# Window attention with group norm on one core: the relative-position bias product moves to another place in the first steps

## The chip, the cores and the metric

One core of a Trainium2 chip. The metric is the time of one execution on the device in microseconds (us), median of several runs. Beside the runs there is one profiled execution, whose trace is read here. The engines: TensorE (PE; PEld is its weight load), VectorE (DVE), ScalarE (ACT), GpSimd (POOL), and SyncE (SP), which issues DMAs.

## What is computed

Cut to what matters (B=32 images, 16 windows of 16 tokens each, 96 channels, 3 heads of 32):

```
g = groupnorm(x, 32 groups, eps=1e-5)         # over 16*16 positions and 3 channels
q, k, v = split(g @ Wqkv + bqkv, 3)           # q scaled by 32**-0.5
attn = softmax(q @ k.T + rel_table[REL_IDX])  # per window and head, 16 x 16
out = x + (attn @ v) @ Wm + bm
```

`rel_table[REL_IDX]` is a 16 x 16 table per head, the same for every window.

## The kernel before

The 32 images are cut into 16 chunks of 512 tokens (two images). The kernel runs 20 steps; in step s, chunk s gets its statistics (load, transpose on TensorE, statistics on VectorE, group product on TensorE), chunk s-1 is normalised on ScalarE and multiplied into q, k and v, chunk s-2 gets its scores, maxima and exponentials, chunk s-3 the product with v, chunk s-4 the output product and the residual. Each engine's program is written out by hand as one function per step, and an engine works strictly in its program's order; semaphores tie the engines together. Two windows (32 tokens, a "pair") are treated as one 32 x 32 block, in which the two off-diagonal 16 x 16 quarters are masked.

The bias enters the scores through the product itself: 32 extra rows of the operand `k_bd` hold the masked bias table, and the matching rows of `q_t` hold an identity. The table is made once, by a chain over three engines:

- `bias()` on TensorE (L706) multiplies a one-hot matrix `key_hot` with the windows `rel_win` of the relative table into `ps_bias`. It waits for the load of `rel_win` (issued by SyncE behind the loads of chunk 0 and of the weights and ahead of that of chunk 1) and for the second of GpSimd's constants.
- `copy_bias()` on VectorE (L517) transposes it into one slot of `k_bd`.
- `mask_bias()` on GpSimd (L345, L348) masks the two quarters. It stands in step 0 of GpSimd's program, right behind the power that gives chunk 0's rstd (L387).
- `spread_bias(0)` on VectorE (L527) copies that slot to all 16 pairs of one parity; `spread_bias(1)` does the other parity a step later. `scores` waits for it.

In the first steps TensorE's program is: in step 0, transposes of chunk 0, warm-up products, the group product of chunk 0 (L837), transposes of chunk 1 (L730), two warm-up products; in step 1, q of chunk 0 in two halves (L854), group product of chunk 1, v (L871), the second-head product of k (L799); in step 2, transposes of chunk 2 (L732), scores of chunk 0 (L787), and so on. The bias product stands between the two halves of q:

```
for half, ready in enumerate((xn_head, xn_ready)):
    ...
    if half == 0:
        bias()
```

VectorE in step 0: statistics (L567 to L573), `group_means` (L612), then `first_rstd` (L618 to L622), which waits for GpSimd's power and gives `shift` (L625), for which ScalarE's normalisation of chunk 0 (L455, two halves) waits. In step 1: `channel_stats` of chunk 1, `copy_bias`, `group_means`, `spread_bias(0)`. In step 2: transposes of k (L541, L543), `channel_stats` of chunk 2 (among it L571, which scales four numbers a channel by -1), `scores_less_max` (L588 row maxima, L595), `group_means`, `spread_bias(1)`, the transpose of the exponentials.

From chunk 1 on, GpSimd turns the group means into rstd and shift (L373, L375, L378, L382, L384), for which ScalarE's normalisation waits. In step 1 two memsets follow on that, of `o_t` (L390) and of half of `v_bd` (L392). From step 4 it also adds the residual (L364).

ScalarE in step 2: copies of k's last head (L442), the copy of k's second head (L411), normalisation of chunk 1, the copy of v, the exponential (L481), and the copies of k and q of chunk 1.

Of the kernel before, what the change touches and what calls it, by code (L numbers as in the profile page):

```python
# [43 lines left out]
def build_preact_window_attention(nc, x, w_qkv, b_qkv, w_m, b_m, rel_table, out):  # L44
# [23 lines left out]
    with ExitStack() as ctx:  # L68
# [431 lines left out]
        def _(dve):  # L500
# [13 lines left out]
            def copy_bias():  # L514

                dve.wait_ge(bias_done, 1)
                nc.vector.transpose(k_bd[C:P, 1, 0, :, :].rearrange("q h k -> q (h k)"), ps_bias).then_inc(bias_copied, 1)  # L517

            def spread_bias(par):

                table = k_bd[C:P, :, :, :, :].rearrange("q s n h k -> q s n (h k)")
                if par == 0:
                    dve.wait_ge(bias_masked, 2)
                else:
                    dve.wait_ge(bias_ready, 1)
                first = table[:, 1 - par, 0:1, :]
                nc.vector.tensor_copy(table[:, par, :, :], first.broadcast_to([PAIR, PAIRS, H * PAIR])).then_inc(bias_ready, 1)  # L527

            def k_last_head(st):
                if st.has(-2):  # L530


                    par = (st.s - 2) % 2
                    dve.wait_ge(v_done, st.n(-2))
                    if st.at(2):
                        dve.wait_ge(act_zeroed, 2)
                    if st.after(-4):
                        dve.wait_ge(s_done, st.n(-4))
                    if st.after(-3):
                        dve.wait_ge(k2_copied, st.n(-3))  # L540
                    nc.vector.transpose(k2_t[P // 2:P, :, :], ps_v[P // 2:P, :, 0:D]).then_inc(k2_t_ready, 1)  # L541
                    for j in range(PPB // 2):
                        last = nc.vector.transpose(k_bd[2 * D:C, par, j::PPB, 2, :], ps_v[j * PAIR:(j + 1) * PAIR, :, 0:D])  # L543
                    last.then_inc(k2_ready, 1)
# [61 lines left out]
            def group_means(st):  # L606
                if st.has(0):

                    dve.wait_ge(group_done, st.n(0))
                    if st.after(-1):  # L610
                        dve.wait_ge(norm_ready, st.n(-1))
                    nc.vector.tensor_reduce(group_stats[:, :, :], g_ps, AX_X, ALU.add).then_inc(group_copied, 1)  # L612

            def first_rstd():

                neg_mean = group_stats[:, 0, :]
                dve.wait_ge(group_copied, 1)
                nc.vector.tensor_tensor(mean_sq[:, :], neg_mean, neg_mean, ALU.mult).then_inc(first_rstd_steps, 1)  # L618
                dve.wait_ge(first_rstd_steps, 1)
                nc.vector.tensor_tensor(var[:, :], group_stats[:, 1, :], mean_sq[:, :], ALU.subtract).then_inc(first_rstd_steps, 1)  # L620
                dve.wait_ge(first_rstd_steps, 2)
                nc.vector.tensor_scalar(var_eps[:, :], var[:, :], 0.0, EPS, ALU.max, ALU.add).then_inc(first_rstd_steps, 1)  # L622

                dve.wait_ge(first_rstd_steps, 4)
                nc.vector.tensor_tensor(shift[:, 0, :], neg_mean, rstd[:, 0, :], ALU.mult).then_inc(norm_ready, 1)  # L625

# [29 lines left out]
            def step(st):  # L656
                k_last_head(st)
                if st.at(CHUNKS):
                    spread_v_low(st)
                channel_stats(st)  # L660
                if st.at(1):
                    copy_bias()
                if not st.drains():
                    scores_less_max(st)
                    reciprocals(st)
                    group_means(st)
                    if st.at(1):
                        spread_bias(0)
                    if st.at(0):
                        first_rstd()  # L670
                    if st.at(2):
                        spread_bias(1)
                    normalise(st)
                    transpose_exp(st)
                    if not st.at(CHUNKS):
                        transpose_o(st)
                else:

                    if st.at(CHUNKS + 1):
                        transpose_o(Step(CHUNKS))  # L680
                    reciprocals(st)
                    scores_less_max(st)
                    if st.at(CHUNKS + 1):
                        normalise(st)
                    transpose_exp(st)
                    if st.at(CHUNKS + 2):
                        normalise(st)
                    transpose_o(st)
                    if st.at(STEPS - 1):
                        copy_tail_y(st)  # L690

            run_steps(step)

        @block.tensor
        def _(pe):
# [5 lines left out]
            def bias():  # L701

                pe.wait_ge(rel_loaded, 16)
                pe.wait_ge(pool_consts, 2)
                rel_q = rel_win[:, :, :].rearrange("r y (x h) -> r h (y x)", h=H)
                nc.tensor.matmul(ps_bias.rearrange("k (h w q) -> k h w q", h=H, w=2),  # L706
                                 key_hot[:, :, :, :].rearrange("r w y x -> r (w y x)"),
                                 rel_q.unsqueeze(2).broadcast_to([BASES, H, 2, WIN]), start=True, stop=True,
                                 tile_position=(0, C)).then_inc(bias_done, 1)
# [116 lines left out]
            def group_stats_product(st):  # L826
                if st.has(0):

                    if st.at(0):
                        pe.wait_ge(pool_consts, 3)  # L830
                    pe.wait_ge(stats_ready, st.n(0))
                    if st.after(-1):
                        pe.wait_ge(group_copied, st.n(-1))
                    if st.after(-4):
                        pe.wait_ge(y_copied, st.n(-4))
                    for col in range(0, C, PAIR):
                        last = nc.tensor.matmul(ps_g[col:col + PAIR, :], group_avg[:, col:col + PAIR],  # L837
                                                chan_stats[:, :, :, :].rearrange("c e a i -> c (e a i)"),
                                                start=True, stop=True, tile_position=(0, col))
                    last.then_inc(group_done, 1)  # L840

            def q_product(st):
                if st.has(-1):
                    par = (st.s - 1) % 2

                    if st.after(-2):
                        pe.wait_ge(q_ready, st.n(-2))
                    if st.at(1):
                        pe.wait_ge(weights_loaded, 16 * 4)
                        pe.wait_ge(dve_consts, 5)  # L850
                        for half, ready in enumerate((xn_head, xn_ready)):
                            cols = slice(half * IMG, (half + 1) * IMG)
                            pe.wait_ge(ready, 1)
                            last = nc.tensor.matmul(ps_q[:, cols], w_qkv_sb[:, 0:C + D], xn_t[:, par, cols], start=True, stop=True)  # L854
                            if half == 0:
                                bias()
                        last.then_inc(q_done, 1)
                    else:
                        nc.tensor.matmul(ps_q[:, :], w_qkv_sb[:, 0:C + D], xn_t[:, par, :], start=True, stop=True).then_inc(q_done, 1)  # L859
# [15 lines left out]
            def step(st):  # L875
                if st.at(0):
                    transpose_x(st)
                    keep_warm(5)
                    group_stats_product(st)
                    transpose_x(Step(1))  # L880
                    keep_warm(2)
                elif st.at(1):
                    q_product(st)
                    group_stats_product(st)
                    v_product(st)
                    k_second_head(st)
                elif not st.drains():
                    transpose_x(st)
                    output_product(st)
                    scores(st)  # L890
                    k_second_head(st)
                    exp_v(st)
                    group_stats_product(st)
                    q_product(st)
                    v_product(st)
                else:

                    exp_v(st)
                    scores(st)
                    output_product(st)  # L900

            run_steps(step)


# [21 lines left out]
```

## Time and profile before

| | us |
|---|---|
| runs shown | 106.67, 106.28, 106.17; median 106.28 |
| the profiled execution | 106.29 |
| its span in the trace | 104.6 |
| busy: PE, PEld, DVE, ACT, POOL | 96.1, 76.8, 91.1, 81.8, 43.4 |

The profiled execution's own time contains what lies around the span. The page of the profile gives the busy time of each engine, the chain of work that ended last with its shares by engine, and groups of instructions; the timeline gives instructions in order of time with their duration. The granted TensorE clock is at full speed in all slices of the page. The first 16 us are the part in which chunk 0 and chunk 1 pass through engines that still wait for one another; from about 21 us on the steps follow each other in a fixed pace.

### The profile page before, as it was taken

The page shows a single profiled execution, that of the slowest core. Times are in us where ns is not written, and L with a number is a line of the kernel's source. Part 1 is how long each engine was busy: PE and PEld are TensorE (multiplying, and loading weights), DVE is VectorE, ACT ScalarE, POOL GpSimd, SP SyncE. Part 2 cuts the span into 40 slices and gives each one's busy share as a digit, 9 for nine tenths or more (in the row PEclk, how much of TensorE's full clock was granted, in tenths as well). Part 3 has the DMA queues.
Part 4 walks back from the last instruction along what each step waited for, and adds up shares of the span by engine and source line. Part 5 has one row for each costly group of instructions (what it writes and reads, how often), then busy time and mean ns, then how long its engine had stood idle before and what let it go on. Part 6 is the DMA issues. An engine that isn't in the chain of part 4 may idle for free.

```text
span 104.6 us, 3813 instructions
## 1 busy us (share of the span) xinstructions
PE 96.1 (92%) x1408; PEld 76.8 (73%) x1408; DVE 91.1 (87%) x263; ACT 81.8 (78%) x169; POOL 43.4 (42%) x106
## 2 busy tenths in 40 slices
PE   5978878799999999999999999999999999998990
PEld 4654445778788888888979798888888886866680
DVE  5744899899999999999999999999999999989951
ACT  6954759688797979797979797979797988999530
POOL 6121898150817162635354443536271808030300
PEclk9999999999999999999999999999999999999999
DMA  1660002423253456162445344362635233202034
GB/s 44 165 152 0 0 0 49 110 77 79 64 143 92 106 127 176 39 166 69 114 113 135 81 121 111 77 158 66 152 99 138 62 90 80 79 0 82 3 96 130
DMA packets 19967, 9.53 MB, mean 91 GB/s; under 512 B 18060, under 2 KB 19949, under 8 KB 19949
## 3 DMA queue, kind: packets, MB, share of 16 engines
q1 hardware_dynamic: 19677, 9.19, 35.2%
q8 instruction: 11, 0.18, 0.8%
q10 hardware_dynamic: 272, 0.10, 0.4%
q14 instruction: 7, 0.06, 0.2%
HBM read 3.30 MB, written 3.15 MB: 62 GB/s over the span
## 4 chain that ended last, share of the span: by engine, by line
DVE 57%; PE 14%; issue 14%; ACT 11%; POOL 1%; DVEq 0%; ACTq 0%
DVE chan_parts L567 10%; DVE o_t L653 8%; DVE k_bd L543 7%; DVE shifted L595 7%; DVE row_max L588 7%; DVE o_n L632 5%; DVE k_t L541 4%; PE ps_q L699 3%; ACT v_bd L468 3%; DVE exp_t L644 2%; DVE chan_sq L570 2%; ACT k_bd L494 2%; ACT k_bd L442 2%; DVE chan_stats L571 2%; ACT q_t L495 1%
## 5 line engine op out<-in xcount | busy, mean ns | idle before, releaser
L364 POOL TENSOR_TENSOR y_out<-y_sb,x_in 128x384 f32<-128x384 f32 x14 | 14.0, 999 | 38.3 <-ACT y_sb L432 31.0
L871 PEld LDWEIGHTS ps_v<-w_qkv_sb,xn_t 128*128 128x128 f32 x128 | 16.7, 192 | 7.2 <-issue 7.2
L455 ACT ACTIVATE xn_t<-ps_x,shift,rstd 96x256 f32<-96x256 f32 x31 | 15.7, 555 | 2.0 <-DVE shift L625 1.2
L871 PE MATMUL ps_v<-w_qkv_sb,xn_t 128*128 128x128 f32 x128 | 17.0, 276 | 0.0
L859 PE MATMUL ps_q<-xn_t,w_qkv_sb 128*128 128x512 f32 x30 | 16.9, 645 | 0.0
L799 PE MATMUL ps_ok<-xn_t,w_qkv_sb 128*32 128x512 f32 x32 | 16.7, 605 | 0.1
L481 ACT ACTIVATE expd<-shifted 128x384 f32<-128x384 f32 (+1 forms) x17 | 8.5, 503 | 10.4 <-DVE shifted L595 10.4
L822 PE MATMUL ps_ok<-v_bd,exp_t 128*32 128x132 f32 x360 | 16.6, 277 | 0.0
L787 PE MATMUL ps_s<-k_bd,q_t 128*32 128x96 f32 x496 | 13.5, 248 | 3.0 <-ACT k_bd L442 1.4
L767 PE MATMUL ps_y<-w_m_sb,o_t 128*128 128x96 f32 x112 | 15.2, 279 | 0.2 <-DVE o_t L653 0.2
L787 PEld LDWEIGHTS ps_s<-k_bd,q_t 128*32 128x32 f32 x496 | 10.6, 109 | 5.4 <-issue 5.4
L767 PEld LDWEIGHTS ps_y<-w_m_sb,o_t 128*128 128x128 f32 x112 | 13.6, 191 | 1.0 <-DVE o_t L653 0.4
L822 PEld LDWEIGHTS ps_ok<-v_bd,exp_t 128*32 128x32 f32 x360 | 12.8, 108 | 0.1
L567 DVE BATCH_NORM_STATS2 chan_parts<-ps_x 96x6 f32<-96x256 f32 x31 | 11.8, 418 | 0.7 <-PE ps_x L732 0.2
L382 POOL TENSOR_TENSOR rstd<-var_eps,mhalf_t 96x2 f32<-96x2 f32 x15 | 10.6, 709 | 2.2 <-POOL var_eps L378 2.2
L653 DVE STREAM_TRANSPOSE o_t<-o_n 96x512 f32<-96x512 f32 (+1 forms) x17 | 10.8, 638 | 0.0
L494 ACT COPY k_bd<-ps_q 32x512 f32<-32x512 f32 x16 | 9.3, 579 | 1.8 <-PE ps_q L854 1.4
L543 DVE STREAM_TRANSPOSE k_bd<-ps_v 32x128 f32<-32x128 f32 x32 | 9.9, 309 | 0.7
L632 DVE TENSOR_TENSOR o_n<-ps_ok,o_rcp 96x512 f32<-96x512 f32 x15 | 10.3, 686 | 0.2
L442 ACT COPY k_bd<-k_t 32x128 f32<-32x128 f32 x32 | 9.4, 293 | 1.3 <-DVE k_t L541 0.7
L595 DVE TENSOR_TENSOR shifted<-ps_s,row_max 128x384 f32<-128x384 f32 (+1 forms) x16 | 8.7, 544 | 1.5
L495 ACT ACTIVATE q_t<-ps_q 96x512 f32<-96x512 f32 x16 | 9.5, 592 | 0.2
(97 smaller groups left out, 151.6 us busy)
## 6 DMA issues: line engine op xcount, KB each, us to landing
x_in<-in_x_dram SPq DMA_DIRECT2D x15, 192.0 KB, 2.8
out_dram<-y_out SPq DMA_DIRECT2D x15, 192.0 KB, 2.4
v_bd<-v_sb SPq DMA_DIRECT2D x56, 49.5 KB, 2.0
x_in<-in_x_dram SPq DMA_DIRECT2D x2, 96.0 KB, 2.2
w_qkv_sb<-in_L_conv_Wqkv_dram SPq DMA_DIRECT2D x1, 108.0 KB
out_dram<-y_out ACTq DMA_DIRECT2D x1, 96.0 KB, 1.8
out_dram<-y_out SPq DMA_DIRECT2D x1, 96.0 KB, 1.8
w_m_sb<-in_L_conv_Wm_dram SPq DMA_DIRECT2D x1, 36.0 KB
```

What stands on the lines that cost most here:

```text
L455: last = nc.scalar.activation(dst, src, ACT.Identity, bias=shift[:, par, i:i + 1], scale=rstd[:, par, i:i + 1])
L543: last = nc.vector.transpose(k_bd[2 * D:C, par, j::PPB, 2, :], ps_v[j * PAIR:(j + 1) * PAIR, :, 0:D])
L567: last = nc.vector.bn_stats(chan_parts[:, i, :], st.x_bank(0, i)[0:C, i * IMG:(i + 1) * IMG])
L595: nc.vector.tensor_tensor(shifted[:, rows, :], s_ps[part][:, rows, :], row_max[:, rows].unsqueeze(2).broadcast_to([P, (b1 - b0) * H, PAIR] ...
L632: nc.vector.tensor_tensor(o_n[:, b0:b1, :, :], st.o_ps(-3, part, b0, b1)[:, :, :, 0:D], o_rcp[:, b0:b1, :].unsqueeze(3).broadcast_to([C, b ...
L653: nc.vector.transpose(o_t[0:C, par, b0 * P:b1 * P], o_n[:, b0:b1, :, :].rearrange("c b j d -> c (b j d)")).then_inc(o_ready, 1)
L767: last = nc.tensor.matmul(y_ps[:, b * C:(b + 1) * C], o[:, b, :], w_m_sb[:, :], start=True, stop=True)
L787: last = nc.tensor.matmul(pair_s.rearrange("q h k -> q (h k)"), q_t[:, par, n, :], k_bd[:, par, n, :, :].rearrange("r h k -> r (h k)"), st ...
L799: nc.tensor.matmul(ps_k1, w_qkv_sb[:, C + D:C + 2 * D], xn_t[:, par, :], start=True, stop=True, tile_position=(0, C)).then_inc(k1_done, 1)
L822: last = nc.tensor.matmul(st.o_ps(-3, part, b0, b1)[h * D:(h + 1) * D, b - b0, :, :], exp_t[:, par, b, h, :], v_bd[:, par, :, b, h, :], st ...
L859: nc.tensor.matmul(ps_q[:, :], w_qkv_sb[:, 0:C + D], xn_t[:, par, :], start=True, stop=True).then_inc(q_done, 1)
L871: last = nc.tensor.matmul(ps_v[:, b, :], xn_t[:, par, b * P:(b + 1) * P], w_qkv_sb[:, 2 * C - D:3 * C], start=True, stop=True)
```

## The change

The bias product moves on TensorE from step 1, between the halves of q, to step 0, behind the group product of chunk 0 and ahead of the transposes of chunk 1. Its transpose moves on VectorE from step 1 into `first_rstd`, between `var_eps` and the wait for GpSimd's power. `spread_bias(0)` moves ahead of `group_means` in step 1. GpSimd's program is the same.

```diff
@@ first_rstd (VectorE)
                 nc.vector.tensor_scalar(var_eps[:, :], var[:, :], 0.0, EPS, ALU.max, ALU.add).then_inc(first_rstd_steps, 1)
 
+                copy_bias()
                 dve.wait_ge(first_rstd_steps, 4)
                 nc.vector.tensor_tensor(shift[:, 0, :], neg_mean, rstd[:, 0, :], ALU.mult).then_inc(norm_ready, 1)
@@ step (VectorE)
                 channel_stats(st)
-                if st.at(1):
-                    copy_bias()
                 if not st.drains():
                     scores_less_max(st)
                     reciprocals(st)
-                    group_means(st)
                     if st.at(1):
                         spread_bias(0)
+                    group_means(st)
                     if st.at(0):
                         first_rstd()
@@ q_product (TensorE)
                             last = nc.tensor.matmul(ps_q[:, cols], w_qkv_sb[:, 0:C + D], xn_t[:, par, cols], start=True, stop=True)
-                            if half == 0:
-                                bias()
                         last.then_inc(q_done, 1)
@@ step (TensorE)
                     transpose_x(st)
                     keep_warm(5)
                     group_stats_product(st)
+                    bias()
                     transpose_x(Step(1))
                     keep_warm(2)
```

## Rows read from the trace of the kernel before

**Rows 1.** The page: the chain that ended last, shares by engine.
```profile
DVE 57%; PE 14%; issue 14%; ACT 11%; POOL 1%; DVEq 0%; ACTq 0%
```

**Rows 2.** The chain in order of time: start us, us, what.
```profile
8.97 0.36 PE ps_s L706 x2
9.33 0.63 PE ps_q L854 x2
...
11.22 0.97 PE ps_ok L799 x2
...
13.76 0.65 DVE chan_stats L571
14.43 0.57 DVE row_max L588
...
15.61 0.52 ACT expd L481
```

**Rows 3.** Line L571 over the run: durations in ns, minimum/median/maximum.
```profile
L571 DVE TENSOR_SCALAR chan_stats<-chan_parts x16: 157/158/729, 5.1 to 85.0; 96x4 f32<-96x4 f32 x16
```

**Rows 4.** Timeline around L571: start us, us, engine, line, operation, [idle before <-releaser].
```profile
13.19 0.19 POOL L384 TENSOR_TENSOR shift<-group_stats,rstd 96x2 f32<-96x2 f32 x1
...
13.44 0.95 POOL L390 MEMSET o_t<- 32x1024 f32 x1
...
13.68 0.73 DVE L571 TENSOR_SCALAR chan_stats<-chan_parts 96x4 f32<-96x4 f32 x1
...
14.44 1.42 POOL L392 MEMSET v_bd<- 128x1584 f32 x1
```

**Rows 5.** Timeline, 9 to 12 us: the bias's later steps, and mean_sq.
```profile
9.37 0.29 DVE L517 STREAM_TRANSPOSE k_bd<-ps_s 32x96 f32<-32x96 f32 x1 [0.75 <-PE ps_s L706]
9.81 0.31 POOL L345 TENSOR_SCALAR_AFFINE_SELECT k_bd<-k_bd 32x96 f32<-32x96 f32 x1 [2.44 <-DVE k_bd L517]
...
10.19 0.16 DVE L612 TENSOR_REDUCE group_stats<-ps_y 96x4 f32<-96x8 f32 x1 [0.53 <-PE ps_y L837]
10.27 0.30 POOL L348 TENSOR_SCALAR_AFFINE_SELECT k_bd<-k_bd 32x96 f32<-32x96 f32 x1
10.60 0.96 DVE L527 COPY k_bd<-k_bd 32x1536 f32<-32x1536 f32 x1 [0.24 <-POOL k_bd L348]
10.65 0.96 POOL L373 TENSOR_TENSOR mean_sq<-group_stats 96x2 f32<-96x2 f32 x1
```

**Rows 6.** Timeline of GpSimd in a later step.
```profile
26.15 1.00 POOL L364 TENSOR_TENSOR y_out<-y_sb,x_in 128x384 f32<-128x384 f32 x1 [2.71 <-ACT y_sb L432]
27.11 0.20 POOL L373 TENSOR_TENSOR mean_sq<-group_stats 96x2 f32<-96x2 f32 x1
...
28.93 0.19 POOL L384 TENSOR_TENSOR shift<-group_stats,rstd 96x2 f32<-96x2 f32 x1
```

**Rows 7.** Timeline, 5 to 9 us: where product and transpose go.
```profile
5.72 1.30 PE L730 MATMUL ps_x<-ident,x_in 128*96 128x128 f32 x8
...
6.43 0.16 DVE L622 TENSOR_SCALAR var_eps<-var 96x2 f32<-96x2 f32 x1
6.67 0.70 POOL L387 TENSOR_TENSOR rstd<-var_eps,mhalf_t 96x2 f32<-96x2 f32 x1 [3.58 <-DVE var_eps L622]
...
7.41 0.16 DVE L625 TENSOR_TENSOR shift<-group_stats,rstd 96x2 f32<-96x2 f32 x1 [0.82 <-POOL rstd L387]
7.48 0.75 DVE L567 BATCH_NORM_STATS2 chan_parts<-ps_x 96x6 f32<-96x256 f32 x2
...
8.06 0.55 ACT L455 ACTIVATE xn_t<-ps_v,shift,rstd 96x256 f32<-96x256 f32 x1
...
8.46 0.16 DVE L573 SCALAR_TENSOR_TENSOR chan_stats<-chan_parts,chan_sq 96x4 f32<-96x4 f32 x1
```

**Rows 8.** Timeline, ScalarE and TensorE ahead of the first scores.
```profile
12.56 0.58 ACT L411 COPY k_bd<-ps_ok 32x512 f32<-32x512 f32 x1
...
13.50 0.87 PE L787 MATMUL ps_s<-k_bd,q_t 128*32 128x96 f32 x32 [0.73 <-ACT k_bd L411]
```

## The prediction

> **What bounds the kernel now.** I read the page first, then the chain of waits in order of time, then the timeline of the first 30 us. The chain is more than half VectorE [rows 1]; from about 21 us on it is VectorE's own work, step after step, and nothing there is touched. So the change is worth exactly what it does to the moment at which VectorE falls into that pace. I therefore follow the chain through the start-up and look for the last point where another engine can still move it. The reader should see three pieces. The bias product stands in the chain for 0.36 us between the halves of q [rows 2]. Then TensorE's products follow one another up to the second-head product of k, and the transposes of chunk 2 directly behind it. Then the chain does not go over the scores, as one would think, but over a small VectorE instruction, L571, with 0.65 us in the chain, after which the row maxima start at 14.43 [rows 2].
>
> L571 is the odd row. It takes 158 ns in the median and 729 ns once [rows 3], and that once it starts at 13.68 while GpSimd's memset of o_t runs (13.44 to 14.39), and ends at 14.41 [rows 4]. Seen the other way round, GpSimd's mean_sq takes 0.96 us beside VectorE's spread of the bias [rows 5] and 0.20 us in a later step [rows 6]. So in this kernel a scale or copy on VectorE and an instruction on GpSimd exclude each other, and whoever comes second waits for the other's end. From the row maxima the chain goes over ScalarE's exponential at 15.61 [rows 2] and through ScalarE's and TensorE's queues without a pause into the steady pace. A row maximum that starts x later or earlier moves the end by x, until something else binds.
>
> **The change, part by part.**
>
> *The bias product leaves q.* Half 1 of q ran at 9.33 because the bias took 8.97 to 9.33 [rows 2]. Its input, the second half of xn_t, was ready at 8.06 + 0.55 = 8.61 [rows 7], so nothing else holds it: it starts at 8.97 and ends at 9.60, 0.36 earlier, and with it the group product of chunk 1, v, k and the transposes of chunk 2, which stand back to back. Bounds: 0 if TensorE pauses there anyway; 0.72 if half 1 could begin the moment its input is there. I take 0.36, the row itself.
>
> *Its new place.* It costs the same 0.36 us ahead of the transposes of chunk 1, which move from 5.72 to 6.08 and end at 7.38 instead of 7.02 [rows 7]. Their reader, VectorE's statistics of chunk 1, starts at 7.48 because it stands behind the shift at 7.41; handing over takes about 0.05 us, so 0.05 remains. The cover is VectorE's wait for rstd; without it every 0.1 us would push the statistics by 0.1. The two waits the bias brings are on key_hot, which the group product's own wait for a later count of the same semaphore has already covered, and on rel_win, whose load is issued ahead of chunk 1's x on the same queue; that x was there at 5.72. What is queued behind these waits are chunk 1's transposes. I cost them at nothing. The two warm-up products end 0.36 later, at about 7.6, still ahead of half 0 of q.
>
> *The transpose of the bias.* 0.29 us [rows 5], now behind var_eps, which ends at 6.59; VectorE then waits for rstd until 7.41 [rows 7]. It runs from 6.62 to 6.91 at no cost; GpSimd's power, 6.67 to 7.37, is the cover. Were the bias late, the shift would be held behind it, and with it the whole of chunk 0.
>
> *The two mask passes.* 0.31 + 0.30 us with 0.15 between [rows 5]. Their input is there before the power ends, so they run from about 7.4 to 8.2 instead of 9.81 to 10.57. GpSimd has nothing else to do then. But the first stands right where VectorE's shift starts, at 7.41 [rows 7]. Where GpSimd's next instruction waits for nothing it begins up to 0.04 us before the one ahead has ended (26.15 + 1.00 = 27.15 against 27.11 [rows 6]), so the mask may start at 7.33, ahead of the shift. No row here has a VectorE instruction of the shift's kind beside a GpSimd one that reads, so its price has two ends: nothing, or the rest of the mask, 7.33 + 0.31 - 7.41 = 0.23, up to 0.36 if the mask starts at 7.43 and still wins. I take nothing. The Trainium skill ("SBUF — State Buffer", section "Who interferes with whom") speaks against that: it says that a VectorE instruction with both inputs in SBUF shares its second read path with GpSimd and waits for a GpSimd instruction that reads SBUF and began first. The shift is such an instruction and the mask such a reader. By the rule the sum grows by about 0.30; this is the first rival below.
>
> *The spread of the bias.* 0.96 us, from 10.60 to 11.56 [rows 5]. It now stands ahead of the group means and runs when the statistics of chunk 1 are done, 8.46 + 0.16 = 8.62 [rows 7], from 8.65 to 9.61; the masks ended at 8.2. Behind it wait the group means, and behind those GpSimd's chain. Their product now ends 0.36 earlier, so the means start at 10.19 - 0.36 = 9.83 [rows 5], 0.22 after the spread is out of the way. Nothing is lost.
>
> *GpSimd's chain for chunk 1* (mean_sq to shift). Before, it lay beside the spread and its first step took 0.96. Now: means end 9.99, GpSimd starts 0.08 later at 10.07, and the chain takes 28.93 + 0.19 - 27.11 = 2.01 us [rows 6]. It ends at 12.08 instead of 13.19 + 0.19 = 13.38 [rows 4], 1.30 earlier: 0.36 from TensorE, 0.94 from the spread.
>
> *What that would give.* k's second-head product ended at 11.22 + 0.97 = 12.19 [rows 2], now at 11.83; ScalarE's copy of it, 12.56 to 13.14 before [rows 8], runs from about 11.93 to 12.51. The scores start 0.36 us behind this copy (13.50 [rows 8]), so now at 12.87, and the row maxima could start at 14.43 - 0.63 = 13.80.
>
> *What takes it back.* Straight behind its chain GpSimd issues two memsets, o_t (0.95) and v_bd (1.42) [rows 4]. They come 1.30 earlier too: o_t from 12.14 to 13.09, v_bd from 13.14 to 14.56. L571 comes only 0.36 earlier, at 13.32. Before, it fell into the short memset, whose end let it go at 14.41; now it falls 0.18 us into the long one and is held until 14.56. The row maxima, which start 0.04 us after a memset's end (14.39 and 14.43 [rows 2, 4]), start at 14.60. That is 0.17 later than before, though the scores are ready 0.8 us ahead of it. The other end of the price is that it slips in ahead of the long memset (second rival).
>
> The sum, from the means: 9.83 + 0.16 + 0.08 + 2.01 + 0.06 + 0.95 + 0.05 + 1.42 + 0.04 = 14.60, against 14.43: +0.17 us. The profiled execution took 106.29 us, of which 104.6 is its span; the median shown is 106.28, the same within 0.01. Forecast: 106.29 + 0.17 = 106.46 us, no change that can be told. About 0.5% (0.53 us) is what a measurement here can tell from none; the three runs before spread by that much.
>
> By the bounds of the first part: with 0 instead of 0.36 the means start at 10.19 and the sum is +0.53 (106.82); with 0.72 they are held by the spread's end to about 9.65 and the sum is -0.01 (106.28).
>
> **The rivals.**
>
> *The shift is caught behind the first mask* (ends slower). It decides if the mask begins before 7.41. The shift of chunk 0 then starts near 7.7, and normalisation, q, statistics, spread and means move with it by 0.30, the middle of the two prices (0.23 and 0.36); the order of L571 and the long memset stays as it is. Time: 106.46 + 0.30 = 106.76, with 0.36 and no other help 106.82. The rule of the Trainium skill ("SBUF — State Buffer", section "Who interferes with whom") would have it so. For it in the rows: the overlap of GpSimd's starts. Against it: no such stall is seen in this trace, and GpSimd's steps that do wait start 0.06 to 0.08 behind the one ahead.
>
> *L571 escapes the long memset* (ends faster). If GpSimd's chain is 0.2 us slower, or TensorE's 0.2 faster, than I count, L571 arrives while the short memset still runs and is let through between the two. Then the scores bind: row maxima at 13.80, -0.63 us, 105.66. For it: the margin is only 0.18 us, a tenth of the chain that makes it. Against it: both sides start from the same moment, the end of half 1, so most errors shift both.
>
> *The change does not free q.* Half 1 stays where it was, because TensorE's pause there is not the bias's: 106.82, as above. Against it: the chain shows the bias alone in that place.
>
> **How the numbers follow.** Forecast 0.42, shift caught 0.25, L571 escapes 0.20, q not freed 0.05, anything else 0.08, half to each side. The likeliest case's own range is 106.28 to 106.82, from the bounds of the first term. With the caught shift it reaches 106.85, and to leave out no more than 2 in 10 it must take in the escape: 105.6 to 106.85. Faster by over 0.5% is nearly all of the escape and part of the rest, 0.21; slower by over 0.5% is the upper third of the caught shift, half of the unfreed q and part of the rest, 0.13; within 0.5%: 0.66.
>
> **What the profile after would show.** Bias transpose near 6.6 to 6.9; transposes of chunk 1 done by 7.4 and its statistics still at 7.48; shift of chunk 0 at 7.41 (7.7 if caught); half 1 of q ending at 9.6; first spread at 8.65 and mean_sq back at 0.2 us; shift of chunk 1 ending near 12.1; memsets at 12.1 and 13.1; L571 over 1 us long, ending with the second memset; row maxima at 14.60. I am wrong if L571 is short (then the time falls by 0.6), if the statistics of chunk 1 start late, or if a row maximum moved in time does not move the end by as much.

## The result

The changed kernel takes 105.88 us in the median (105.61 to 106.03, six runs), the kernel before 106.34 us (106.17 to 106.67, six runs): a ratio of 0.9954 with a 95% interval of 0.9943 to 0.9965. That is 0.46 us less, where the forecast was 0.17 us more; the time is within the stated range, the direction is wrong. The profiled execution took 106.03 us with a span of 104.3. Everything in its trace lies about 0.07 us later than in the trace of before, from the first transposes on (the shift of chunk 0 stands at 7.48 instead of 7.41 [rows 7]); below, times are compared from that shift on where it matters.

The page's chain, shares by engine (answers to [rows 1]):

```profile
DVE 49%; PE 23%; issue 13%; ACT 11%; POOL 1%; DVEq 0%; ACTq 0%
```

The chain in order of time (start us, us, what), answering to [rows 2]:

```profile
8.38 1.10 PE ps_q L853 x4
...
10.74 0.97 PE ps_ok L798 x2
...
13.28 1.35 DVE chan_stats L571
...
14.63 0.04 DVE row_max L588
...
14.70 0.57 DVE shifted L595
15.29 0.52 ACT expd L481
```

The bias is gone from q: both halves run in one piece of 1.10 us. L571 now stands in the chain for 1.35 us, the row maxima for 0.04. The subtraction (L595), whose end starts the exponential, begins at 14.70; in [rows 2] the maxima alone ran from 14.43 to 15.00.

The timeline where the moved work went (start us, us, engine, line, operation), answering to [rows 5, 7, 8]:

```profile
6.21 1.11 PE L729 MATMUL ps_x<-ident,x_in 128*96 128x128 f32 x8
...
6.70 0.29 DVE L517 STREAM_TRANSPOSE k_bd<-ps_s 32x96 f32<-32x96 f32 x1
6.75 0.70 POOL L387 TENSOR_TENSOR rstd<-var_eps,mhalf_t 96x2 f32<-96x2 f32 x1 [3.64 <-DVE var_eps L622]
...
7.48 0.16 DVE L626 TENSOR_TENSOR shift<-group_stats,rstd 96x2 f32<-96x2 f32 x1 [0.50 <-POOL rstd L387]
7.52 0.32 POOL L345 TENSOR_SCALAR_AFFINE_SELECT k_bd<-k_bd 32x96 f32<-32x96 f32 x1
7.67 0.76 DVE L567 BATCH_NORM_STATS2 chan_parts<-ps_x 96x6 f32<-96x256 f32 x2
...
7.98 0.30 POOL L348 TENSOR_SCALAR_AFFINE_SELECT k_bd<-k_bd 32x96 f32<-32x96 f32 x1
...
8.85 0.96 DVE L527 COPY k_bd<-k_bd 32x1536 f32<-32x1536 f32 x1
...
9.84 0.16 DVE L612 TENSOR_REDUCE group_stats<-ps_y 96x4 f32<-96x8 f32 x1
...
10.15 0.19 POOL L373 TENSOR_TENSOR mean_sq<-group_stats 96x2 f32<-96x2 f32 x1 [1.87 <-DVE group_stats L612]
...
12.70 0.87 PE L786 MATMUL ps_s<-k_bd,q_t 128*32 128x96 f32 x32 [0.41 <-ACT k_bd L411]
```

And around L571, answering to [rows 4]:

```profile
11.93 0.20 POOL L384 TENSOR_TENSOR shift<-group_stats,rstd 96x2 f32<-96x2 f32 x1
...
12.18 0.95 POOL L390 MEMSET o_t<- 32x1024 f32 x1
...
13.19 1.42 POOL L392 MEMSET v_bd<- 128x1584 f32 x1
13.20 1.43 DVE L571 TENSOR_SCALAR chan_stats<-chan_parts 96x4 f32<-96x4 f32 x1
...
13.62 1.01 DVE L588 TENSOR_REDUCE row_max<-ps_s 128x12 f32<-128x384 f32 x1
...
14.70 0.56 DVE L595 TENSOR_TENSOR shifted<-ps_s,row_max 128x384 f32<-128x384 f32 x1
```

The subtraction in the trace of before, to compare:

```profile
15.02 0.56 DVE L595 TENSOR_TENSOR shifted<-ps_s,row_max 128x384 f32<-128x384 f32 x1
```

The reader should see two things here. GpSimd's long memset does hold L571, from 13.20 to 14.63, as forecast. But the row maxima behind it do not stand still: they start at 13.62, as soon as the scores are there (12.70 + 0.87 = 13.57), and end at 14.63 together with L571, the instruction ahead of them. VectorE's program is kept in order, but a later instruction started, and did its work, while an earlier one was still held. So the subtraction follows the memset's end by 0.09 us and not by 0.63. Counted from the shift of chunk 0, it starts 14.70 - 7.48 = 7.22 us later, against 15.02 - 7.41 = 7.61 in the trace of before: 0.39 earlier.

### The profile page after: what moved, and what is told of

Same layout as the page of the kernel before. It is cut to its first block, busy times and chain, and to the rows that moved or that the text cites. A ratio compares the mean times of both kernels' runs of the same rounds, so it can differ in the third digit from the quotient of the medians.

```text
span 104.3 us, 3813 instructions
## 1 busy us (share of the span) xinstructions
PE 95.8 (92%) x1408; PEld 76.9 (74%) x1408; DVE 91.2 (87%) x263; ACT 81.9 (79%) x169; POOL 42.8 (41%) x106
## 4 chain that ended last, share of the span: by engine, by line
DVE 49%; PE 23%; issue 13%; ACT 11%; POOL 1%; DVEq 0%; ACTq 0%
DVE chan_parts L567 8%; DVE shifted L595 6%; DVE o_t L654 6%; DVE k_bd L543 6%; DVE row_max L588 6%; DVE o_n L633 4%; PE ps_q L698 3%; DVE k_t L541 3%; PE ps_v L868 3%; ACT v_bd L468 3%; PE ps_s L786 3%; DVE chan_stats L571 2%; DVE exp_t L645 2%; PE ps_q L856 2%; PE ps_y L766 2%
## 5 line engine op out<-in xcount | busy, mean ns | idle before, releaser
L595 DVE TENSOR_TENSOR shifted<-ps_s,row_max 128x384 f32<-128x384 f32 (+1 forms) x16 | 8.7, 545 | 1.5
L588 DVE TENSOR_REDUCE row_max<-ps_s 128x12 f32<-128x384 f32 (+1 forms) x16 | 9.2, 574 | 0.6 <-PE ps_s L786 0.4
```

Of the source, the lines that this page charges most:

```text
L588: nc.vector.tensor_reduce(row_max[:, rows], s_ps[part][:, rows, :], AX_X, ALU.max).then_inc(max_ready, 1)
L595: nc.vector.tensor_tensor(shifted[:, rows, :], s_ps[part][:, rows, :], row_max[:, rows].unsqueeze(2).broadcast_to([P, (b1 - b0) * H, PAIR] ...
```

## The experiments

Two theories after the result. A: L571 is held by the long memset, the maxima run underneath, and the memset's end sets the subtraction, which sets the time. B: the gain is only TensorE's earlier q, and the hold of L571 sets nothing. All ratios are against runs of the kernel before on the same chip (medians 106.41 for e1 to e4, 106.32 for e5 to e8).

### e1: the row maxima wait for L571 and L573

```diff
# scores_less_max, on the changed kernel
+                        if st.at(2):
+                            dve.wait_ge(stats_ready, st.n(0))
                         dve.wait_ge(s_done, st.n(-2, part))
                         nc.vector.tensor_reduce(row_max...
```

> The changed kernel (105.88 us), with one wait more in step 2 alone: the row maxima wait until the statistics instruction behind L571 has ended. Theory A (L571 is held by GpSimd's long memset as forecast, but the row maxima behind it run all the same and end with it, which is where the forecast lost 0.5 us): they now run from about 14.65 to 15.21 instead of ending at 14.63, the subtraction moves from 14.70 to 15.24, and the time rises by about 0.54 to 106.4. Theory B (the gain comes from TensorE's earlier q and the memset holds nothing that matters): no change, 105.9.

The wait is for L573, the instruction behind L571, which is held with it and ends at the same moment. Measured: median 106.59, ratio 1.0009 (0.9991 to 1.0027), 0.6 us above the changed kernel by the ratios (1.0009 against 0.9954). Timeline of e1 around L571 (line numbers are 2 higher behind the edit):

```profile
13.15 1.42 POOL L392 MEMSET v_bd<- 128x1584 f32 x1
13.16 1.43 DVE L571 TENSOR_SCALAR chan_stats<-chan_parts 96x4 f32<-96x4 f32 x1
...
14.63 0.56 DVE L590 TENSOR_REDUCE row_max<-ps_s 128x12 f32<-128x384 f32 x1
15.22 0.56 DVE L597 TENSOR_TENSOR shifted<-ps_s,row_max 128x384 f32<-128x384 f32 x1
```

This is the schedule that the forecast drew, with the maxima at 14.63 behind the memset, and it gives the forecast's time. Forced to wait, the maxima cost the whole gain. The hold has a second reader, TensorE's group product of chunk 2, which waits for L573 and has q of chunk 1 behind it; in e1 these start at 14.65 and 14.82, as in the changed kernel (14.69 and 14.87). Only the maxima and what follows them moved, so the time goes by the subtraction. Whether the hold costs anything in the changed kernel itself, where the maxima run underneath, is decided by e2, e6 and e5.

### e2 and e6: the long memset first

```diff
# GpSimd, step 1, on the changed kernel (output_product then waits for 2 of pool_zeroed)
-                    nc.gpsimd.memset(o_t[C:P, :, :], 1.0).then_inc(pool_zeroed, 1)
-                    pool.wait_ge(pool_zeroed, 1)
                     nc.gpsimd.memset(v_bd[:, 1, ...], 0.0).then_inc(pool_zeroed, 1)
+                    pool.wait_ge(pool_zeroed, 1)
+                    nc.gpsimd.memset(o_t[C:P, :, :], 1.0).then_inc(pool_zeroed, 1)
```

> The changed kernel with GpSimd's two memsets in the other order, the long one (v_bd, 1.42 us) first. Theory A: L571, arriving at 13.20, is held only until the long memset's end near 13.61, before the scores are ready at 13.6; the row maxima end at 14.19 instead of 14.63, the subtraction starts at 14.22 instead of 14.70, and the time falls by about 0.45 to 105.4. Theory B: no change, 105.9.

> The swap of the two memsets once more, because its one profile showed TensorE's products at their slow pace (421 ns a warm-up product) until 9 us, where the others turn fast (272 ns) before 6.3 us. If that was one execution's chance: a profile with L571 held only to about 13.6, the subtraction at about 14.2, and 105.3. If the swap itself does it: slow products until 9 us again and 106.2.

Measured: e2 105.35 (ratio 0.9932, 0.9900 to 0.9963), e6 105.39 (0.9904, 0.9879 to 0.9929). Timeline of e6 around L571:

```profile
11.99 1.42 POOL L390 MEMSET v_bd<- 128x1584 f32 x1
...
13.14 0.29 DVE L571 TENSOR_SCALAR chan_stats<-chan_parts 96x4 f32<-96x4 f32 x1
...
13.46 0.95 POOL L392 MEMSET o_t<- 32x1024 f32 x1
13.55 0.56 DVE L588 TENSOR_REDUCE row_max<-ps_s 128x12 f32<-128x384 f32 x1
...
14.15 0.56 DVE L595 TENSOR_TENSOR shifted<-ps_s,row_max 128x384 f32<-128x384 f32 x1
```

L571 is held for 0.29 us instead of 1.43, the maxima take their own 0.56, and the subtraction starts at 14.15 instead of 14.70 (0.49 earlier, counted from the shift of chunk 0). The work is the same to the instruction; only the order on GpSimd differs. Theory B, which has the hold set nothing, falls here. Three of e2's seven runs lie near 106.2; the one of them that was profiled shows TensorE at a slow pace, told of in the last section. e6's six runs lie between 105.31 and 105.42.

### e3: TensorE's part alone

```diff
# on the kernel before: bias() moved as in the change; copy_bias() and spread_bias(0) stay where they were
-                            if half == 0:
-                                bias()
...
                     group_stats_product(st)
+                    bias()
                     transpose_x(Step(1))
```

> The kernel before with the bias product alone moved, its transpose and the spread where they were. Theory A: q's second half ends 0.4 earlier as in the changed kernel; the spread lies beside mean_sq again, so GpSimd's chain ends near 12.9 and the short memset (12.9 to 13.9) holds L571 to 13.9; the subtraction starts near 14.5, and the second spread waits for the long memset until 15.35: between 105.7 and 105.9, as fast as the whole change or a little faster, so that VectorE's part of the change is worth nothing. Theory B: 105.9 too, since TensorE's part is the gain.

Measured: 105.64, ratio 0.9927 (0.9911 to 0.9942): faster than the whole change, whose interval begins at 0.9943, and a little below the 105.7 to 105.9 that was expected. Timeline of e3:

```profile
12.65 0.95 POOL L390 MEMSET o_t<- 32x1024 f32 x1
...
13.05 0.57 DVE L571 TENSOR_SCALAR chan_stats<-chan_parts 96x4 f32<-96x4 f32 x1
...
13.66 1.42 POOL L392 MEMSET v_bd<- 128x1584 f32 x1
13.68 0.56 DVE L588 TENSOR_REDUCE row_max<-ps_s 128x12 f32<-128x384 f32 x1
...
14.27 0.56 DVE L595 TENSOR_TENSOR shifted<-ps_s,row_max 128x384 f32<-128x384 f32 x1
```

With GpSimd's chain not freed from the spread, its memsets come half a microsecond later, L571 falls into the short one and is let go at 13.62. That is 0.3 earlier than expected (13.9), since the memsets came earlier than expected, and it is the moment at which the scores are ready too (13.62). The maxima then take their usual 0.56 us, though they lie wholly beside the long memset. VectorE's part of the change, which frees that chain, costs about 0.3 us.

### e4: the group means ahead of the spread again

```diff
# step (VectorE), on the changed kernel
+                    group_means(st)
                     if st.at(1):
                         spread_bias(0)
-                    group_means(st)
```

> The changed kernel with the group means ahead of the first spread again. Theory A: the spread runs from 10.0 to 10.96 and holds mean_sq, GpSimd's chain ends near 12.95, L571 falls into the short memset (13.0 to 13.95) and the row maxima end at 14.2 instead of 14.63; but the second spread, due at 15.0, waits for the long memset until 15.4. Between 105.5 and 105.9. Theory B: 105.9.

Measured: 105.59, ratio 0.9916 (0.9898 to 0.9933). Timeline of e4:

```profile
9.88 0.96 DVE L527 COPY k_bd<-k_bd 32x1536 f32<-32x1536 f32 x1
...
10.00 0.88 POOL L373 TENSOR_TENSOR mean_sq<-group_stats 96x2 f32<-96x2 f32 x1 [1.75 <-DVE group_stats L612]
...
13.18 0.50 DVE L571 TENSOR_SCALAR chan_stats<-chan_parts 96x4 f32<-96x4 f32 x1
...
14.30 0.56 DVE L595 TENSOR_TENSOR shifted<-ps_s,row_max 128x384 f32<-128x384 f32 x1
...
15.11 0.96 DVE L527 COPY k_bd<-k_bd 32x1536 f32<-32x1536 f32 x1
```

The spread holds mean_sq to 0.88 us again, and that is an advantage: it puts the memsets where L571 meets the short one (12.71 to 13.66). It is the order of spread and means, nothing else of VectorE's part, that loses the 0.3 to 0.4 us. The second spread, at 15.11, was not held by the long memset after all, which ended just then (13.71 to 15.13).

### e5: the long memset in two halves

```diff
# GpSimd, step 1, on the changed kernel (SyncE then waits for 3 of pool_zeroed)
-                    nc.gpsimd.memset(v_bd[:, 1, :, ...], 0.0).then_inc(pool_zeroed, 1)
+                    nc.gpsimd.memset(v_bd[:, 1, 0:2, ...], 0.0).then_inc(pool_zeroed, 1)
+                    pool.wait_ge(pool_zeroed, 2)
+                    nc.gpsimd.memset(v_bd[:, 1, 2:4, ...], 0.0).then_inc(pool_zeroed, 1)
```

> The changed kernel with the long memset cut into two halves of about 0.75 us, in the same place and order. Theory A (an instruction of GpSimd that has begun holds L571 to its end, and that end sets the subtraction): L571, arriving at 13.20, is let go at the seam near 13.96 instead of 14.61; the row maxima then end with the scores' own pace at 14.2, the subtraction starts at 14.25 instead of 14.70: about 105.4, 0.45 below the changed kernel. Theory B (the hold does not set the time): 105.9.

Measured: 105.35, ratio 0.991 (0.989 to 0.993). Timeline of e5 (line numbers 3 higher; L574 is the L571 of the others):

```profile
13.17 0.76 POOL L393 MEMSET v_bd<- 128x792 f32 x1
13.21 0.74 DVE L574 TENSOR_SCALAR chan_stats<-chan_parts 96x4 f32<-96x4 f32 x1
...
13.62 0.56 DVE L591 TENSOR_REDUCE row_max<-ps_s 128x12 f32<-128x384 f32 x1
13.99 0.76 POOL L395 MEMSET v_bd<- 128x792 f32 x1
14.21 0.56 DVE L598 TENSOR_TENSOR shifted<-ps_s,row_max 128x384 f32<-128x384 f32 x1
```

L571 is let go at the seam, 13.95, before the second half starts at 13.99. The maxima ran their own 0.56 us, over half of it while L571 was still held. The hold goes with the single instruction, not with the amount cleared.

### e7: the bias product behind the transposes of chunk 1

```diff
# on the kernel before: bias() out of q_product, as in e3
                     transpose_x(Step(1))
+                    bias()
                     keep_warm(2)
```

> The kernel before with the bias product behind the transposes of chunk 1 instead of ahead of them, its transpose and the spread where they were. If what counts is only that the product leaves the place between the halves of q: as fast as moving it ahead of the transposes, 105.6. If the place ahead of the transposes costs something (chunk 1's statistics 0.1 later, or TensorE's pace turning later): up to 0.2 faster and no execution near 106.5.

Measured: 105.66, ratio 0.9935 (0.9909 to 0.9961), against e3's 0.9927: the place ahead of the transposes neither costs nor gives anything that these runs show. Its profile has the subtraction at 14.25 and chunk 0's shift at 7.35, e3's at 14.27 and 7.33.

### e8: the swap where it should do nothing

The edits of e3 and e2 together.

> TensorE's part alone (bias product moved, VectorE's program as before) with the two memsets swapped. A control: there GpSimd's chain ends near 12.6, so the long memset put first would run from 12.65 to 14.07 and hold L571 to 14.1, no longer than the row maxima need (14.24). Theory A: no change against TensorE's part alone, 105.6, though the same swap is worth half a microsecond in the changed kernel. If the swap helps by itself, whatever L571 meets: 105.2.

Measured: 105.66, ratio 0.994 (0.9916 to 0.9965), no different from e3. Timeline of e8:

```profile
12.95 1.42 POOL L390 MEMSET v_bd<- 128x1584 f32 x1
...
13.14 0.87 PE L787 MATMUL ps_s<-k_bd,q_t 128*32 128x96 f32 x32 [0.85 <-ACT k_bd L411]
13.20 1.19 DVE L571 TENSOR_SCALAR chan_stats<-chan_parts 96x4 f32<-96x4 f32 x1
...
14.07 0.56 DVE L588 TENSOR_REDUCE row_max<-ps_s 128x12 f32<-128x384 f32 x1
...
14.66 0.56 DVE L595 TENSOR_TENSOR shifted<-ps_s,row_max 128x384 f32<-128x384 f32 x1
```

L571 is held twice as long as in e3 (1.19 us against 0.57), and yet this hold sets nothing: it ends at 14.39, while the maxima, which start with the scores (13.14 + 0.87 = 14.01), need until 14.63. So the same swap that takes half a microsecond from the changed kernel is worth nothing here. A hold costs only what it lasts beyond the maxima's own end. Hold and maxima came 0.3 to 0.4 us later than expected (14.1 and 14.24), in an execution whose transposes of chunk 1 were slow (last section).

### All together

| kernel | subtraction start less chunk 0's shift, us | against before | time of that profiled execution less the median before |
|---|---|---|---|
| before | 15.02 - 7.41 = 7.61 | | |
| changed | 14.70 - 7.48 = 7.22 | -0.39 | 106.03 - 106.34 = -0.31 |
| e1 | 15.22 - 7.44 = 7.78 | +0.17 | 106.68 - 106.41 = +0.27 |
| e2 | 14.97 - 7.49 = 7.48 | -0.13 | 106.18 - 106.41 = -0.23 |
| e3 | 14.27 - 7.33 = 6.94 | -0.67 | 105.77 - 106.41 = -0.64 |
| e4 | 14.30 - 7.45 = 6.85 | -0.76 | 105.58 - 106.41 = -0.83 |
| e5 | 14.21 - 7.49 = 6.72 | -0.89 | 105.38 - 106.32 = -0.94 |
| e6 | 14.15 - 7.42 = 6.73 | -0.88 | 105.35 - 106.32 = -0.97 |
| e7 | 14.25 - 7.35 = 6.90 | -0.71 | 105.53 - 106.32 = -0.79 |
| e8 | 14.66 - 7.48 = 7.18 | -0.43 | 105.95 - 106.32 = -0.37 |

The start of one subtraction in step 2 accounts for the time of each kernel within 0.1 us. The start itself follows from two rows: except in e1, where they are made to wait, the maxima start 0.05 to 0.06 us behind the end of the scores; and except in the changed kernel and in e1, L571 has ended before the maxima end, so they take their own 0.56 us. The fastest versions are e5 and e6, about 0.5 us under the changed kernel and 1.0 under the one before.

## Why the prediction was wrong

**What failed.** The step was "The row maxima, which start 0.04 us after a memset's end (14.39 and 14.43 [rows 2, 4]), start at 14.60", the last term of the sum. It read one coincidence in [rows 2, 4] as a rule: before, the memset ended at 14.39, and the scores, 13.50 + 0.87 = 14.37 [rows 8], came at the same moment, so the maxima could not have started earlier for either reason. By the later runs it was the scores: the 0.06 us from 14.37 to 14.43 is what the maxima stand behind the scores everywhere, and in the kernel before the hold of L571 set nothing. I took the memset as the cause, though the prediction itself noted that the scores would be far ahead after the change. Measured: they start with the scores (13.62) and end with the hold (14.63); the subtraction comes at 14.70 instead of 15.19. With this step alone put right and every other term as forecast, an estimate from these rows is 14.56 + 0.09 = 14.65 for the subtraction against 15.02 before, 0.37 us less instead of 0.17 more. e1 puts the forecast's schedule into the kernel, and its ratio of 1.0009 is the forecast's +0.17 us within the interval.

**What held.** That the moment of VectorE's row maxima and subtraction passes to the end one to one: shown by the table, within 0.1 us. That two engines exclude each other instruction by instruction: L571 took 1.43 us beside the long memset, 0.74 beside a half, 0.57 beside the short one in e3, and 0.16 alone. The Trainium skill ("SBUF — State Buffer", section "Who interferes with whom") states both sides of what is seen: a VectorE instruction in a two-port mode and one of GpSimd exclude each other, the first to issue going on and the other blocked whole; and a VectorE instruction with at most one SBUF input outside those modes does not contend with GpSimd. The trace agrees with the first by L571, though no row names its mode, and with the second by the maxima, which read PSUM: in e3 they took 0.56 us, from 13.68 to 14.24, wholly beside the long memset (13.66 to 15.08). So the 1.01 us in the changed kernel come from L571 ahead of them and not from the memset itself. The statement in the prediction that a scale or copy and a GpSimd instruction exclude each other was right; that the maxima stand still behind the scale was not.

**The other terms.** q's second half gained more than the 0.36 of its row: it ended at 8.38 + 1.10 = 9.48, 2.00 us behind the shift, against 9.33 + 0.63 = 9.96, 2.55 behind it, before. That is 0.55, still inside the bounds given (0 to 0.72); the 0.19 more is that the two halves, which took 0.67 and 0.63 with the bias between them, take 1.10 in one piece. The statistics of chunk 1 were to stay in place and came 0.12 later (7.67 - 7.48 = 0.19, against 7.48 - 7.41 = 0.07), though the transposes they read had ended at 7.32. It is 0.19 in e1, e4, e5 and e6 too, and 0.07 to 0.08 in e3 and e7, so it comes with VectorE's part of the change; by what, no run shows. So the spread ended at 9.81, and the means, at 9.84, stood behind it, where 0.22 us of room was forecast; they moved by 0.42, and not by the 0.55 of q. GpSimd's chain ended at 12.13 (forecast 12.08), the memsets started at 12.18 and 13.19 (12.14 and 13.14). The margin between L571 and the long memset was forecast as 0.18 and was 0.01 us (13.20 and 13.19; 0.01 in e1 and 0.04 in e5, which have the same order). That the hold came as forecast is thus in part luck.

**The rivals.** The shift was not caught: it started at 7.48 and the first mask at 7.52, so no run shows what a reading GpSimd instruction does to it. "L571 escapes the long memset" did not happen in the changed kernel; that 105.88 still lies in the stated range, whose lower end stands for this escape, is luck. What the escape would have been worth is seen in e5 and e6, where the hold was made short: forecast -0.63 us, measured about -0.95, of which q's extra 0.19 explains the larger part of the difference. q was freed. The sign was lost on one misread start, and with it the forecast that VectorE's part would merely return the gain: by e3 and e4 it returns 0.3 to 0.4 us of about 0.8.

## What to carry to other kernels

An instruction of VectorE that is held by GpSimd need not hold everything behind it: look in the trace whether the next one has other operands and runs underneath. What counts is whether the hold lasts beyond the end of that next one: 1.43 us of hold cost 0.5 us in the changed kernel, 1.19 us cost nothing in e8. When two possible causes end as close as the memset and the scores did here (14.39 and 14.37), take neither as the rule. Freeing a chain on GpSimd also moves what stands behind it; cutting the long memset behind it (e5), or putting it first (e6), was worth 0.5 us here. Before adding the second part of a change, time the first alone: here it was the better kernel.

## What the runs showed that was not expected

TensorE's products change their pace some microseconds into the kernel, at a moment that differs between executions, while the granted clock reads full (1.00) throughout. The same warm-up product takes 421 ns at first and 272 ns at last in the changed kernel, and in e2's profiled execution not even the last ones, after 8 us, were fast. Warm-up products of the changed kernel and of e2 (durations in ns, minimum/median/maximum):

```profile
L698 PE MATMUL ps_q<-warm_t x18: 272/421/421, 1.1 to 7.3; 128*128 128x256 bf16 x18
```

```profile
L698 PE MATMUL ps_q<-warm_t x18: 396/421/421, 1.1 to 8.3; 128*128 128x256 bf16 x18
```

TensorE's timeline in that execution of e2:

```profile
5.80 0.53 PE L705 MATMUL ps_s<-rel_win,key_hot 25*32 25x96 f32 x2
6.25 2.02 PE L729 MATMUL ps_x<-ident,x_in 128*96 128x128 f32 x8
8.06 0.63 PE L698 MATMUL ps_q<-warm_t 128*128 128x256 bf16 x2
```

The eight transposes take 2.02 us instead of 1.11, and this execution took 106.18 us, where the four faster runs of e2 and the six of e6 took 105.25 to 105.42. Its subtraction starts 7.48 us behind the shift of chunk 0, against 6.73 in e6, and that difference of 0.75 is most of the 0.8 us. e8's profiled execution, at 105.95, has it in part (transposes 1.55 us), that of the kernel before a little (1.30). What changes the pace, no run shows. The kernel before has single runs up to 107.02 too, without a profile. Whether the product's place ahead of the transposes makes the late turn likelier, the runs do not settle.
